# Re-loading the transposed-side regions from two DMA queues, in transfers of 512 KB

### What does this kernel compute?

```python
def _message(X, A, W):
    deg = jnp.sum(A, axis=1, keepdims=True)
    A_norm = A / jnp.where(deg > 0, deg, 1.0)
    return A_norm @ X @ W

h = jnp.maximum(_layernorm(x, axis=-1), 0.0)      # x: (8192, 128)
out = x + _message(h, adj, W_in) + _message(h, adj.T, W_out)
```

### Which lines change?

SyncE now issues two transfers for each region (quadrants 0 and 1) and ScalarE the other two (quadrants 2 and 3), where SyncE issued sixteen. Each is 512 KB instead of 128 KB, with the same rows of 1 KB. ScalarE issues its two after the first col_hi of the region before, and those of region 0 at the start of the kernel. VectorE's wait counts 4 transfers for each region instead of 16.

```diff
@@ SyncE, load_region
                 turn = REGIONS * p + j
                 wait(sp, col_t_done, REGION_TILES * (turn - 1))
                 first_col = REGION * QUAD_REGIONS[j]
-                for q in range(Q):
-                    for a in (0, 2, 1, 3):
-                        quad = first_col + SPAN * a
-                        sp.dma_start(squares[S * a:S * a + S, turn % BUFS, Q * q:Q * q + Q],
-                                     adj_squares[p][:, q, :, quad:quad + SPAN]).then_inc(squares_loaded[turn % BUFS], 16)
+                for a in (0, 1):
+                    quad = first_col + SPAN * a
+                    sp.dma_start(squares[S * a:S * a + S, turn % BUFS].rearrange("p (q b) w -> p q b w", b=Q),
+                                 adj_squares[p][:, :, :, quad:quad + SPAN]).then_inc(squares_loaded[turn % BUFS], 16)
@@ ScalarE
+            def load_upper_region(p, j):
+
+                turn = REGIONS * p + j
+                wait(act, col_t_done, REGION_TILES * (turn - 1))
+                first_col = REGION * QUAD_REGIONS[j]
+                for a in (2, 3):
+                    quad = first_col + SPAN * a
+                    act.dma_start(squares[S * a:S * a + S, turn % BUFS].rearrange("p (q b) w -> p q b w", b=Q),
+                                  adj_squares[p][:, :, :, quad:quad + SPAN]).then_inc(squares_loaded[turn % BUFS], 16)
@@ ScalarE, split_units, after the ACTIVATE that writes col_hi
+                    if k in QUAD_UNITS and QUAD_UNITS.index(k) % REGION_TILES == 0:
+                        following = QUAD_UNITS.index(k) // REGION_TILES + 1
+                        if following < REGIONS:
+                            load_upper_region(p, following)
+                        elif not last:
+                            load_upper_region(p + 1, 0)
@@ ScalarE, start of the program
             act.dma_start(w_out_sb[:, :], w_out).then_inc(w_loaded, 16)
+            load_upper_region(0, 0)
             deviation(0)
@@ VectorE, transpose_quad
-                    dve.wait_ge(squares_loaded[slot], 16 * Q * Q * (turn // BUFS + 1))
+                    dve.wait_ge(squares_loaded[slot], 16 * Q * (turn // BUFS + 1))
```

### Where does the old version spend its time?

The page is one execution under the profiler, slowest core; times in us unless marked ns, Lnnn a source line. Parts: engine busy times, 40 slices in busy tenths (PEclk is TensorE's granted clock), DMA queues, the critical chain, the costliest instruction groups (busy, mean ns, idle before and its releaser), DMA issues.

```text
span 1702.3 us, 27861 instructions
## 1 busy us (share of the span) xinstructions
PE 1647.5 (97%) x7936; PEld 1404.7 (83%) x7936; DVE 1332.6 (78%) x2362; ACT 1290.2 (76%) x4152; POOL 1317.8 (77%) x1094
## 2 busy tenths in 40 slices
PE   4889999999999999999999999999999999999997
PEld 3667888888888888888888888888888888888876
DVE  6998777787777877777787878777787777877775
ACT  4777877777777777777777778777777777777663
POOL 3667888888788787888878788787878878787774
PEclk9999999999999999999999999999999999999998
DMA  9999999999899989999898999989899998999983
GB/s 286 302 299 288 317 275 280 280 289 297 252 310 266 292 261 297 294 272 289 264 305 266 289 291 265 289 272 290 282 276 302 269 285 271 290 288 270 291 253 106
DMA packets 361691, 474.94 MB, mean 279 GB/s; under 512 B 29249, under 2 KB 218945, under 8 KB 361537
## 3 DMA queue, kind: packets, MB, share of 16 engines
q1 hardware_dynamic: 343680, 456.76, 89.4%
q10 hardware_dynamic: 17856, 16.39, 3.2%
HBM read 456.52 MB, written 16.52 MB: 278 GB/s over the span
## 4 chain that ended last, share of the span: by engine, by line
PE 90%; DVE 4%; issue 2%; ACTq 1%; ACT 1%; SPq 1%; POOL 1%; DMA 0%; DVEq 0%
PE out L531 13%; PE out L533 13%; PE out L532 13%; PE col_t L446 9%; PE out2b L509 7%; PE out2b L515 7%; PE out2b L512 7%; PE out2a L509 7%; PE out2a L515 6%; PE out2a L512 6%; DVE acc L740 2%; ACTq L580 1%; PE proj L460 1%; DVE col_t L858 1%; PE proj L475 1%
## 5 line engine op out<-in xcount | busy, mean ns | idle before, releaser
L413 POOL TENSOR_TENSOR row_lo<-quad_nat,row_hi 128x512 fp32r<-128x512 f32 x640 | 817.4, 1302 | 233.3 <-ACT row_hi L634 232.9
L874 DVE TENSOR_TENSOR col_lo<-col_t,col_hi 128x512 fp32r<-128x512 f32 x1024 | 698.8, 682 | 349.9 <-ACT col_hi L644 347.9
L644 ACT ACTIVATE col_hi<-col_t 128x512 fp32r<-128x512 f32 x1024 | 608.1, 594 | 345.2 <-PE col_t L446 316.8
L413 POOL TENSOR_TENSOR row_lo<-plain_nat,row_hi 128x512 fp32r<-128x512 f32 x384 | 492.2, 1303 | 136.3 <-ACT row_hi L634 136.3
L531 PE MATMUL out<-col_hi,h_hi 128*128 128x512 f32 x1024 | 437.9, 428 | 27.6 <-DVE col_lo L874 23.5
L858 DVE STREAM_TRANSPOSE col_t<-squares 128x512 f32<-128x512 f32 x640 | 456.1, 713 | 5.9 <-DMA squares<-in_adj 5.9
L446 PE MATMUL col_t<-ident,plain_nat 128*128 128x128 f32 x1536 | 418.1, 273 | 9.6 <-DMA plain_nat<-in_adj 9.6
L634 ACT ACTIVATE row_hi<-quad_nat 128x512 fp32r<-128x512 f32 x640 | 400.9, 626 | 24.7 <-PE out2a L515 10.2
L533 PE MATMUL out<-col_hi,h_lo 128*128 128x512 f32 x1024 | 406.3, 397 | 0.0
L532 PE MATMUL out<-col_lo,h_hi 128*128 128x512 f32 x1024 | 400.3, 391 | 0.0
L446 PEld LDWEIGHTS col_t<-ident,plain_nat 128*128 128x128 f32 x1536 | 305.5, 199 | 24.1 <-issue 9.5
(11 more groups left out here) (68 smaller groups left out, 1292.9 us busy)
## 6 DMA issues: line engine op xcount, KB each, us to landing
squares<-in_adj SPq DMA_DIRECT2D x1280, 128.0 KB, 4.3
quad_nat<-in_adj SPq DMA_DIRECT2D x160, 1024.0 KB, 6.9
plain_nat<-in_adj SPq DMA_DIRECT2D x96, 1024.0 KB, 8.4
rows<-in_x ACTq DMA_DIRECT2D x16, 256.0 KB, 3.5
hp_hi<-h_hi_rows SPq DMA_DIRECT2D x15, 256.0 KB, 3.5
hp_lo<-h_lo_rows SPq DMA_DIRECT2D x15, 256.0 KB, 4.4
y_rows<-rows ACTq DMA_DIRECT2D x15, 256.0 KB, 4.2
acc<-in_x SPq DMA_DIRECT2D x40, 64.0 KB, 4.9
```

Of the source, the lines that this page charges most:

```text
L413: nc.gpsimd.tensor_tensor(row_lo[:, k % RING, :], row_tile(k), row_hi[:, k % RING, :].bitcast(F32), ALU.subtract).then_inc(row_lo_done, 1)
L644: nc.scalar.activation(col_hi[:, slot, :], col_t[k % RING][:, :], ACT.Copy, accum_out=colsum[:, t, half:half + 1]).then_inc(col_hi_done, 1)
L874: nc.vector.tensor_tensor(col_lo[:, slot, :], col_t[k % RING][:, :], col_hi[:, slot, :].bitcast(F32), ALU.subtract).then_inc(col_lo_done, 1)
```

### What were the times without the change?

| what | value |
|---|---|
| time, median of 3 runs | 1710.88 us (1706.99 to 1713.1) |
| the profiled execution's own time, and its span | 1704.13 us, 1702.3 us |
| busy: TensorE / VectorE / ScalarE / GpSimd | 97% / 78% / 76% / 77% |
| granted TensorE clock, mean | 0.994 of full |
| moved by DMA | 474.94 MB, mean 279 GB/s |
| loads of squares | 1280 of 128 KB, all issued by SyncE |

### Did it help?

The edit cost 3.4% of the run time.

| | before | after |
|---|---|---|
| time, median of 4 runs | 1711.18 us (1706.99 to 1713.1) | 1770.32 us (1760.33 to 1776.42) |
| ratio, 95% interval | | 1.0343 [1.029, 1.0397] |
| span of the profiled execution | 1702.3 us | 1757.9 us |
| granted TensorE clock, mean | 0.994 | 0.989 |
| loads of squares | 1280 of 128 KB | 320 of 512 KB |

First the stretch of the earlier trace rows again, in the trace after the change (busy time of PE, PEld, DVE, ACT, POOL; clock, DMA share, GB/s).

A forecast was written before the change was run, and what follows sets the result against it. The prediction took TensorE to bound the kernel, busy 1198.19 of 1200 us. It summed 1710.9 - 2 (earlier start) + 5 (ScalarE's issues) to about 1714 us, range 1701 to 1738.

The forecast's parts named there:

- faster transfers have little to give: DMA loads: share 0.93 but almost no waits, so at most the 5.9 us wait near the start to gain, about 2 expected.
- The rival it named: ScalarE's issues held up making descriptors for two queues; 0.5 us per pair reaches TensorE, 40 us, about 1750; slower 0.35.
- the 5 us that the prediction counted for ScalarE: ScalarE's 1.1 us issue pair delays row_hi, then row_lo; about 0.1 us may reach TensorE 79 times, 8 at most, 5 counted.
- The 2 us to be won at the start: Kernel start: region 0's upper half is asked for at once, returning about 2 us of VectorE's 5.9 us wait for squares.

### Why was the prediction wrong?

The prediction was no measurable difference, 1714 us with a range of 1701 to 1738; the kernel takes 1770 us (ratio 1.0343 [1.029, 1.0397]).

**The main cause** is the order in which the second copy of the matrix is written into SBUF. Before, consecutive transfers of 128 KB went to quadrants 0, 2, 1, 3 and so alternated between partitions 0 to 63 and 64 to 127. After, each 512 KB goes into one quadrant, and SyncE's two into the same half. With only the order changed (one queue, transfers of 128 KB, first all for partitions 0 to 63, then all for 64 to 127) the kernel before took 1815 us instead of 1709, a ratio of 1.0637 [1.0606, 1.0668]. With the source columns exchanged, so that only the reads or only the writes were in runs, it took 1711 us when the writes alternated and 1815 us when they did not (one run each). With transfers of 128 KB that alternate halves, two queues take 1715.6 us, so nearly the whole loss goes when the alternation comes back.

**How it reaches the end.** Stretches in which only these rows of 1 KB move ran at 258 GB/s before and 209 GB/s after. For 80 regions of 2.1 MB, 168 MB, that is 650 us and 803 us, an estimate from the two rates: 153 us more on DMA engines that were already at a busy share of 0.93 between 400 and 1600 us. If a share of 1.0 were the limit, 0.07 of a run of about 1700 us, some 120 us, was free, an estimate too; as the share reached 1.05 after the change, it only says that the slack was of about that order. The squares themselves still came in time (5.4 us of waits, before 5.9), as they are asked for a region ahead. The loads of the quad blocks, which are asked for only when a buffer comes free, landed 9.7 us after their issue instead of 6.9 (median), ScalarE waited 49.8 us for them instead of 3.4, GpSimd's low half followed late, and TensorE waited 39.6 us for it instead of 11.9. The span grew by 55.6 us. By the profile 39.3 us of that is more idle time of TensorE, of which its waits for the low half make 27.7 and its wait for a copy on ScalarE (told below) 10.4; 16.3 us is more busy time for the same 7936 matmuls. A part of the busy time is clock: the mean granted clock went from 0.994 to 0.989, which by 0.005 of 1758 us is an estimate of 9 us, and behind a wait of 3.02 us it was 0.52 (1.2 GHz) for 3.4 us.

**The step that failed** is the one that the transfers could only become faster: it read the DMA share of 0.93 beside almost no waits as "faster transfers have little to give", and never priced the other direction. A resource at 0.93 whose users do not wait has little slack, and a slower transfer uses that up. That the same bytes in rows of the same length would move at the same rate was taken for granted, so this term stood at nothing; the rate fell by 19%, from 258 to 209 GB/s, and the order of the writes alone cost 106 us in the kernel before.

**The rival it named** (slower, about 1750 us, since issues on ScalarE would be held up) had the right side and the wrong cause. The forecast had priced one issue at 0.55 us; it took a median of 0.646, at most 1.713, so most were not held up. A burst of ScalarE work of about that length at the places of the issues, with all loads as before, took 1731.7 us, 1.0133 [1.0118, 1.0148]. So the 5 us that the prediction counted for ScalarE were too low for a burst that occupies the engine fully: 22 us, 0.28 us at each of 80 places and not 0.1. What the issues cost in the change itself was not isolated. The trace shows one path that the prediction did not have: it followed the issues to the low half, but at the start of a panel they stand in front of ScalarE's copy of the last panel's sums, and TensorE's wait for that copy went from 1.2 to 11.6 us. With 640 shorter issues on ScalarE and the alternation kept, second queue and issues together cost 6 us (1.0044 [1.0026, 1.0061]).

**The 2 us to be won at the start** did not come. VectorE's wait for the first squares went from 5.9 to 4.7 us, but TensorE's wait for the first plain block went from 9.6 to 13.9 us and VectorE's for x from 4.9 to 8.1. That the early issue of the upper half of region 0 takes DMA time from these first inputs would fit: without it, in the two kernels that kept one queue and changed only the order or only the size, the wait for the first plain block was 9.2 and 10.4 us.

**Size and queue.** With four transfers of 512 KB on one queue the kernel took 1785.6 us, 1.0437 [1.0395, 1.0479]. That they lose because they lengthen the runs in one half fits the order of the three times (128 KB 1709 us, 512 KB 1786, and 1 MB 1815, this one in transfers of 128 KB); whether the size adds something of its own is open. The second queue gave some of that back, from 1786 to 1770 us; how, no run isolates. The two queues seldom wrote squares at the same time: by the packets between 200 and 1600 us, four fifths of the rows of 1 KB moved in 1 us slices in which one queue carried over 95% of them. But ScalarE's rows also moved beside SyncE's blocks, from 1143 to 1149 us of the trace at 293 to 303 GB/s together, which would fit.

The Trainium skill, "SBUF — State Buffer", section "Door 1: The DMA port swizzle (why `[64,N]` ≈ `[32,N]`)", has a map of the DMA ports: +32 partitions stay on the same port, +64 go to the other port of the cluster, so partitions 0 to 63 reach 8 of 16 ports. Half of its ceiling of 435 GB/s gives an estimate of 218 GB/s for writes into one half. The 207 to 209 GB/s measured in such runs agree with that, and the 258 GB/s with alternation lie above it; that the ports are the reason is argued, since the runs show only that the half matters. The Trainium skill, "DMA: Bandwidth & Descriptors", section "Rules for kernel authors", advises to coalesce many small transfers into one large one, and calls transfers under 64 KB mostly overhead. Here, above that size, 512 KB instead of 128 KB took 4.4% longer, so the measurement decides against it where the larger transfer covers one quadrant.

### What carries over to other kernels?

When a load is split by groups of partitions, keep consecutive transfers alternating between partitions 0 to 63 and 64 to 127: here that half decided about 1709 or 1815 us, and a second queue with alternation changed 6 us. Where the DMA share is above 0.9 and nobody waits, price a slower transfer as well as a faster one, and look for the loads that are issued late, since here these and not the slower ones made the engines wait. To find such a cause, change only the order of the transfers, and then exchange sources among destinations to part reads from writes. Before moving issues to another engine, look at what stands behind them in its program and is waited for by the engine that bounds the kernel.

### What was not expected of the hardware?

The same 343,680 packets and 456.76 MB on one queue took 89.4% of 16 engines over 1702.3 us or 99.0% over 1805.8 us, by the order of the destinations alone. A row of 1 KB took 64 ns on average with the halves alternating and 86 ns in runs of 1 MB, while the rows of 2 KB of the blocks went from 95 to 99 ns.
